# Issuing the attention scores of two heads in a row on TensorE, in the expert units of a fused adaLN, attention and MoE kernel

## The diff under test

In an expert unit TensorE issues the scores of chunks c and c+1 at every even c, and then the other work of chunk c and that of chunk c+1. In attention units the order stays. No other engine's program is touched, and the waits of each chunk's scores are the same ones.

```diff
+            def scores(f, c):
...
+
             def body(f):
                 u, m = f.u, f.m
                 p, w, z, q = u + 4, u - 1, u - 2, u + 1
+                paired = f.scores == 'f'
                 for c in range(CH):
-                    maxima = f.maxima if c >= LAG else f.maxrow
-                    if f.scores:
-                        n = CH * u + c
-                        if c == 0:
-                            pe.wait_ge(s_mld, 32 * (u + 1))
-                        ge(pe, s_exp, n - 1)
-                    if maxima:
-                        ahead, j = 2 if c >= LAG else 1, (c - LAG) % CH
-                        n = CH * (u + ahead) + j
-                        if c == LAG:
-                            pe.wait_ge(s_stack, 32 * (u + 3))
-                        ge(pe, s_red, n - 1)
-                        i = (m + ahead) % RING
-                    for t in range(NT):
...
+                    if not paired:
+                        scores(f, c)
+                    elif c % 2 == 0:
+                        scores(f, c)
+                        scores(f, c + 1)
                     if due(f.maxrow, "max turn", c):
```

More of the change, by code:

```diff
@@ L930, in values @@
                 last.then_inc(s_pv, 1)
+            def scores(f, c):
+                u, m = f.u, f.m
+                maxima = f.maxima if c >= LAG else f.maxrow
+                if f.scores:
+                    n = CH * u + c
+                    if c == 0:
+                        pe.wait_ge(s_mld, 32 * (u + 1))
+                    ge(pe, s_exp, n - 1)
+                if maxima:
+                    ahead, j = 2 if c >= LAG else 1, (c - LAG) % CH
+                    n = CH * (u + ahead) + j
+                    if c == LAG:
+                        pe.wait_ge(s_stack, 32 * (u + 3))
+                    ge(pe, s_red, n - 1)
+                    i = (m + ahead) % RING
+                for t in range(NT):
+                    if f.scores:
+                        r, rows_o = half(c)
+                        scored = te.matmul(ps_t[c % 2][:, t * S:(t + 1) * S], kst[m][rows_o, r, t * P:(t + 1) * P],
+                                           qst[m][rows_o, r], start=True, stop=True)
+                    if maxima:
+                        r, rows_o = half(j)
+                        last = te.matmul(ps_s[c % 2][:, t * S:(t + 1) * S], qst[i][rows_o, r, t * P:(t + 1) * P],
+                                         kst[i][rows_o, r], start=True, stop=True)
+                if f.scores:
+                    scored.then_inc(s_T, 1)
+                if maxima:
+                    last.then_inc(s_S, 1)
             def body(f):
```

## The program it belongs to

```python
h = layernorm(x) * (1 + ca) + sa                  # x: 16 x 256 x 128, one modulation row per batch
x = x + ga * attn_block(h)                        # pre-norm attention, 16 heads of 8, residual inside
h = layernorm(x) * (1 + cb) + sb
x = x + gb * moe(h)                               # 4 experts, the top 2 of each batch are weighted

def moe(x):                                       # every expert is a whole encoder layer
    ...
    scores = einsum("bhqd,bhkd->bhqk", q, k) / scale
    attn = softmax(scores, axis=-1)
    o = einsum("bhqk,bhkd->bhqd", attn, v) @ ow.T + ob
    x = layernorm(x + o)
    return layernorm(x + relu(x @ l1w.T + l1b) @ l2w.T + l2b)
```

## The kernel as it stood

| | before |
|---|---|
| median of 3 runs | 950.4 us |
| profiled execution: time / span | 946.08 us / 944.3 us |
| PE busy | 819.7 us (87%) |
| DVE busy | 723.1 us (77%) |
| ACT busy | 661.2 us (70%) |
| POOL busy | 554.3 us (59%) |
| mean granted TensorE clock | 0.987 |
| PE share of the chain that ended last | 63% |
| row maxima (`nmax`), VectorE | 768 x 678 ns |
| exponentials (`prob`), ScalarE | 768 x 598 ns |

### Its profile

The page is one execution under the profiler, slowest core; times in us unless marked ns, Lnnn a source line. Parts: engine busy times, 40 slices in busy tenths (PEclk is TensorE's granted clock), DMA queues, the critical chain, the costliest instruction groups (busy, mean ns, idle before and its releaser), DMA issues.

```text
span 944.3 us, 28121 instructions
## 1 busy us (share of the span) xinstructions
PE 819.7 (87%) x8204; PEld 441.6 (47%) x8204; DVE 723.1 (77%) x1890; ACT 661.2 (70%) x1398; POOL 554.3 (59%) x829
## 2 busy tenths in 40 slices
PE   1378888788878888799999999999999999999983
PEld 0223443344434434355555555555555555555552
DVE  3187989889978888688788788788788788788532
ACT  1216787787876777678777877877877877877750
POOL 4655666666654343366666656657657657655454
PEclk9999999999999999999999999999999999999996
DMA  6842433423334445556756656656656656654120
GB/s 197 308 144 79 132 107 113 125 79 117 121 91 130 142 125 147 165 162 178 209 155 196 188 155 200 189 155 199 185 163 192 183 168 189 182 167 125 55 86 7
DMA packets 189975, 141.83 MB, mean 150 GB/s; under 512 B 9508, under 2 KB 178596, under 8 KB 189876
## 3 DMA queue, kind: packets, MB, share of 16 engines
q1 hardware_dynamic: 187604, 139.43, 49.4%
q10 hardware_dynamic: 2272, 1.31, 0.5%
HBM read 99.50 MB, written 40.42 MB: 148 GB/s over the span
## 4 chain that ended last, share of the span: by engine, by line
PE 63%; issue 10%; DVE 10%; POOL 8%; ACT 5%; DMA 2%; POOLq 1%; ACTq 1%; SPq 0%; DVEq 0%
PE ps_t L954 16%; PE ps_c L927 15%; PE ps_f L1056 7%; PE ps_f L1050 7%; DVE nmax L825 5%; PE ps_m L1035 5%; PE ps_p L1001 4%; PE ps_s L958 3%; PE ps_p L1011 2%; PE ps_m L979 2%; ACT prob L645 1%; PE ps_f L991 1%; POOL rem L540 1%; POOL parts L541 1%; ACT qk L701 1%
## 5 line engine op out<-in xcount | busy, mean ns | idle before, releaser
L825 DVE TENSOR_REDUCE nmax<-ps_s 128x2 f32<-128x512 f32 x768 | 512.1, 678 | 128.1 <-PE ps_s L958 125.9
L645 ACT ACTIVATE prob<-ps_t 128x512 f32<-128x512 f32 x768 | 443.2, 598 | 186.5 <-PE ps_t L954 170.1
L954 PE MATMUL ps_t<-qst,kst 64*128 64x256 bf16 x1536 | 281.6, 275 | 38.6 <-DVE nmax L825 30.3
L958 PE MATMUL ps_s<-kst,qst 64*128 64x256 bf16 x1536 | 288.1, 281 | 8.1 <-DVE nmax L825 5.1
L927 PE MATMUL ps_c<-prob,vx 128*32 128x256 f32 x3072 | 208.3, 389 | 0.0
L954 PEld LDWEIGHTS ps_t<-qst,kst 64*128 64x128 bf16 x1536 | 93.2, 94 | 220.1 <-DVE nmax L825 95.4
L927 PEld LDWEIGHTS ps_c<-prob,vx 128*32 128x32 f32 x3072 | 81.5, 110 | 69.0 <-issue 28.9
L540 POOL TENSOR_TENSOR rem<-qk,parts 128x512 f32<-128x512 f32 x48 | 55.5, 1156 | 95.3 <-ACT parts L702 95.3
L958 PEld LDWEIGHTS ps_s<-kst,qst 64*128 64x128 bf16 x1536 | 92.6, 95 | 21.8 <-DVE nmax L825 14.9
L1050 PE MATMUL ps_f<-y1T,wp 128*128 128x256 f32 x256 | 71.1, 401 | 2.7 <-ACT hid L677 1.9
L1056 PE MATMUL ps_f<-wp,hid 128*128 128x128 f32 x512 | 67.3, 286 | 1.2 <-ACT hid L677 0.9
(11 more groups left out here) (129 smaller groups left out, 1131.0 us busy)
## 6 DMA issues: line engine op xcount, KB each, us to landing
qst<-qk_s SPq DMA_DIRECT2D x48, 512.0 KB, 4.0
kst<-qk_s SPq DMA_DIRECT2D x48, 512.0 KB, 5.1
wp<-wp_d SPq DMA_DIRECT2D x32, 579.0 KB, 4.1
qk_s<-parts SPq DMA_DIRECT2D x96, 192.0 KB, 2.0
qk_s<-parts SPq DMA_DIRECT2D x96, 128.0 KB, 2.0
rows<-row_d SPq DMA_DIRECT2D x32, 384.0 KB, 4.7
wq<-wq_d SPq DMA_DIRECT2D x32, 193.0 KB, 2.9
mod<-mod_s SPq DMA_DIRECT2D x16, 384.0 KB, 7.3
```

The source lines that it names most:

```text
L645: a.activation(prob[:, c % 8], ps_t[c % 2][:], ACT.Exp, scale=SCALE).then_inc(s_exp, 1)
L825: ve.tensor_reduce(nmax[:, (m if c >= LAG else m + 1) % 2, :, j], ps_s[c % 2][:].rearrange("p (t k) -> p t k", t=NT), AX.X, ALU.max, negat ...
L954: scored = te.matmul(ps_t[c % 2][:, t * S:(t + 1) * S], kst[m][rows_o, r, t * P:(t + 1) * P], qst[m][rows_o, r], start=True, stop=True)
L958: last = te.matmul(ps_s[c % 2][:, t * S:(t + 1) * S], qst[i][rows_o, r, t * P:(t + 1) * P], kst[i][rows_o, r], start=True, stop=True)
```

## Expected

TensorE was taken to bound the expert units; 0.6 us saved against 0.8 us of added waits made a unit about 0.2 us longer, 6 us over 32 units, so 956 us, range 944 to 968.

## Timing with the edit

The kernel needs nearly the same time, 0.18% more.

The kernel after takes 950.45 us (median of 20 runs, 948.11 to 952.13), the kernel before in the runs beside it 948.33 us (20 runs). The ratio is 1.0018 with a 95% interval of 1.0010 to 1.0026: slower by 0.2%, or 2 us, where 6 us were forecast.

The account below looks back on a forecast made before the run.

Parts of the forecast that it names:

- TensorE bounds a full unit: Expert units: TensorE takes 17.56 us a unit with hardly a gap; VectorE and ScalarE are busy about four fifths.
- the second chunk of a pair would wait: Scores in expert units: chunk 3 waits 0.4 us, chunk 5 about 0.2, chunk 13 0.3 (0.2 before); all waits 0.8 more.
- A wait of 0.1 us for the hidden layer's second half: Before TensorE's second product: the hidden layer's second half would end last and cost 0.1 us a unit.
- a joined pair saves at most 0.6 us a unit: Scores on TensorE: each joined pair saves 0.12 us; five newly joined pairs save at most 0.6 us a unit.
- all 32 expert units behave like the one looked at: Expert units: one unit's loss of about 0.2 us was taken for all 32 units, 6 us.
- The rival: Expert units: VectorE and ScalarE catch up, only chunk 3 waits; 0.2 us a unit gained, 944 us; over 0.5% faster: 0.2.

## Looking back

### Why the prediction was wrong in size

**The main cause.** The new order saves TensorE's time, and waits for the readers of the score buffers, above all for the row maxima of VectorE, take it back. (A chunk is one head's scores; 16 chunks, 0 to 15, make a unit.) In a full expert unit (18 to 43, where TensorE has all its work) 0.84 us saved stand against 0.77 us of new waits; the six lean units at the two ends (16, 17 and 44 to 47, where TensorE has less work) lose about 3.0 us together. The sum, 2.2 us, agrees with the 2.1 us of the timed runs. With maxima over half the keys (414 ns each instead of 679) in both kernels the same change made the kernel 13.4 us faster (931.54 to 918.10 us), with 13.6 us gained over 25 full units and 1.5 us still lost at the two ends.

**That TensorE bounds a full unit, and that the second chunk of a pair would wait: right.** Before, the scores of chunk c+1 came behind two separate pieces of other work since chunk c-1, so VectorE had one maximum to do in each. In the new order both chunks of a pair come at once, about 0.2 us apart, VectorE has two maxima to do behind one stretch of other work, and it still has its own other work between them. In the unit looked at the pairs took 0.97, 0.85 and 0.87 us where a free pair takes 0.54: waits of 0.43 (chunk 3), 0.31 (chunk 5) and 0.33 us (chunk 13, for ScalarE). Before, the last was 613.00 - 612.16 - 0.54 = 0.30 already, where the prediction read 0.2. The waits grew by 0.77 us; 0.8 was forecast. A wait of 0.1 us for the hidden layer's second half, also forecast, did not come: it ended at 617.94 and the second product began at 618.11.

**That a joined pair saves at most 0.6 us a unit: the first step that failed.** The five newly joined pairs saved 0.53 us (0.64 or 0.65 to 0.54 each). But joining the scores also joins the work behind them, and the prediction put that at nothing. In the kernel before, TensorE's timeline:

```profile
601.48 0.71 PE L979 MATMUL ps_m<-wq,hT 128*128 128x128 f32 x4
602.12 0.28 PE L954 MATMUL ps_t<-qst,kst 64*128 64x256 bf16 x1
...
602.44 0.66 PE L1001 MATMUL ps_p<-ident,csb 128*128 128x128 f32 x4
603.03 0.28 PE L954 MATMUL ps_t<-qst,kst 64*128 64x256 bf16 x1
...
610.40 1.13 PE L1050 MATMUL ps_f<-y1T,wp 128*128 128x256 f32 x4
611.47 0.28 PE L954 MATMUL ps_t<-qst,kst 64*128 64x256 bf16 x1
...
611.79 0.44 PE L1040 MATMUL ps_p<-ident,cn 128*128 128x128 f32 x2
612.16 0.28 PE L954 MATMUL ps_t<-qst,kst 64*128 64x256 bf16 x1
...
613.00 0.71 PE L1011 MATMUL ps_p<-wp,cnT 128*128 128x128 f32 x4
```

The value projection and the transposes behind it took (602.12 - 601.48) + (603.03 - 602.44) = 1.23 us apart and take 606.20 - 605.12 = 1.08 together. The hidden layer's second half and the context transposes took (611.47 - 610.40) + (612.16 - 611.79) = 1.44 us apart and take 615.06 - 613.78 = 1.28. That is 0.31 us more, 0.84 in all, against waits of 0.77: this unit went from 17.56 to 17.50 us, the 25 full units from 17.57 to 17.53 on average, where 0.2 us more was forecast. The section Key Properties of the page TensorEngine Tiling (Array Packing) of the Trainium skill says that a change of tiling mode drains TensorE. This case agrees as far as it goes: scores run as 64*128 tiles and most other work as 128*128, and each meeting of like with like saved 0.1 to 0.2 us. Where value products (128*32) followed 128*128 work directly nothing was saved: 608.42 - 607.05 = 1.37 us, as 0.38 + 1.00 before. That the change of tiles is what costs this time was not tested by itself.

**That all 32 expert units behave like the one looked at: the second step that failed.** The prediction multiplied one unit's loss by 32. Joining pairs in the full units 18 to 43 alone gave 947.29 us against 948.81 (ratio 0.998), and joining them in the six lean units 16, 17 and 44 to 47 alone gave 952.38 us (1.0035). The lean units carry the whole loss. The two steps missed in opposite directions: for the 26 full units a loss of about 5 us was forecast and they gained some 0.8, for the 6 lean ones a loss of about 1 us and they lost 3.0. That the kernel came out slower, as forecast, is in this sense luck. Unit 17 shows how a lean unit loses. The maximum of chunk 7 stands on VectorE behind a reciprocal that waits for the second context transposes, and there is no hidden layer in this unit to cover the two. The timeline of TensorE after the change:

```profile
376.60 0.66 PE L1011 MATMUL ps_p<-ident,csb 128*128 128x128 f32 x4
377.19 0.28 PE L953 MATMUL ps_t<-qst,kst 64*128 64x256 bf16 x1
...
378.25 0.27 PE L953 MATMUL ps_t<-qst,kst 64*128 64x256 bf16 x1 [0.66 <-DVE nmax L825]
...
378.57 1.13 PE L1045 MATMUL ps_m<-hT,wq 128*128 128x256 f32 x4
```

VectorE in the same stretch:

```profile
377.29 0.26 DVE L803 RECIPROCAL rden<-ps_p 128x16 f32<-128x16 f32 x1 [0.59 <-PE ps_p L1011]
377.47 0.63 DVE L825 TENSOR_REDUCE nmax<-ps_s 128x2 f32<-128x512 f32 x1
```

The q and k projections, 1.06 us of work that is ready, now stand behind chunk 9, which waits for that maximum. Before the change they stood ahead of chunk 9 and filled the same time:

```profile
374.71 0.28 PE L954 MATMUL ps_t<-qst,kst 64*128 64x256 bf16 x1
...
375.04 1.13 PE L1035 MATMUL ps_m<-hT,wq 128*128 128x256 f32 x4
```

Counted from the unit's start (366.63 before, 369.12 after) the second context transposes began at 7.50 and 7.48 us, so up to there nothing was lost. The projections behind them began at 375.04 - 366.63 = 8.41 us before and at 378.57 - 369.12 = 9.45 us after, and the unit lost 1.10 us (21.75 against 20.65 to the start of unit 18).

**A cost that was in no sum.** Unit 16 lost 1.15 us. Its output projection came about 0.4 us later, because chunk 13's scores, now ahead of it, waited 0.60 us for ScalarE. That moved VectorE's addition of the residual from just before a subtraction of GpSimd to just behind its start, and it took 1.27 us instead of 0.42. With that subtraction held back until VectorE was through, the addition took 0.41 us and unit 17 started 0.85 us earlier; two units on, 0.34 us of it were left. Of the 1.08 us of the last stretch, 0.86 lie in units 44 to 47 (64.60 us against 63.74 to the second product of unit 47) and come with the order. The rest lies behind them and was also there with the old order in these units. How the 0.86 us divide among waits was not tested.

**The rival.** The strongest other outcome named was 944 us, with VectorE and ScalarE catching up in the longer stretches. Its catching up did not come: chunks 3, 5 and 13 all waited as the main forecast had it. Its sign was right for the full units (0.03 to 0.06 us gained, not 0.2), for another reason, the joined other work. With chunks 2 to 5 issued one by one and the other pairs joined, the waits of chunks 3 and 5 are gone, and a full unit takes 17.35 us, 5.2 us less than before over 25 units.

### What to carry to other kernels

With two buffers, issuing two producers in a row gives up the work that stood between them and hid the reader; count what a joined pair saves on both sides, scores and other work, against the wait of its second member for the reader, and look at each wait by itself, as some pairs pay and others do not. Do the sum for every kind of unit: the few at the start and end of a pipeline, where the producing engine has slack, can lose more than all the full ones gain. And work that is ready should not be put behind an instruction that waits: here the ready q and k projections of unit 17, now behind the scores of chunk 9, began 1.04 us later for it.

### What the runs showed of the hardware

VectorE and GpSimd held each other up, whoever came second. An addition of two tensors in SBUF, 0.42 us alone, took 1.27 us when it started 0.17 us behind a GpSimd subtraction of 1.16 us; when it started 0.03 us ahead, the subtraction took 1.40 us instead. The section "SBUF: two separate sides" of the page SBUF — State Buffer of the Trainium skill calls this an exclusive lock on a shared port pair, held for the whole instruction. These numbers agree in kind, and not quite in size: the late addition ended 0.28 us after the subtraction, 0.14 less than it takes alone, and the subtraction grew by 0.24 us with 0.39 us of the addition still ahead. Row maxima, which read PSUM, ran beside the same GpSimd instructions at their usual 0.68 us.

After a wait of TensorE of 1.96 us at the start of unit 17 the granted clock, in the profiled run with joined pairs at the ends alone, was 0.50 from 372 to 374 us, the lower of its two levels (1.2 GHz), and 16 value matmuls took 1.93 us instead of 1.07. The kernel after, with a wait of 1.97 us at the same place, kept 1.00 (2.4 GHz) through the same stretch. So equal waits were followed by either level, and one profile does not tell what such a stretch costs.
